# Loads and weight preparation in another order in a fused adaLN, attention and mixture-of-experts kernel

## The edit

The loads of query and key weights go ahead of those of value and output weights, into other buffers. The modulation, its gates and the split of the query weights move into iterations -2 and -1 of the pipeline, the fold of the value weights into the steps of iteration 0, and the preparation of the biases into iteration 1. The expert weights are loaded later, in sixteen pieces through two staging buffers, and piece j is split in iteration j + 2, its high part in step 5 and its low part in step 7. The diff, cut:

```diff
+        stage = [h2_late[:, :, :].rearrange("p b t -> p (b t)")[:, k * F:(k + 1) * F] for k in range(2)]
...
+        wq_sb, wk_sb, wv_sb, wo_sb = [q_t[k // 2][:, :, :].rearrange("p h t -> p (h t)")[:, k % 2 * HD:(k % 2 + 1) * HD]
+                                      for k in range(4)]
+        wvt_sb, wvo_sb = [k_t[1][:, :, :].rearrange("p h t -> p (h t)")[:, k * HD:(k + 1) * HD] for k in range(2)]
...
-        def expert_weights(n, h):
-
-            e = n * E // 2 + h // 2
-            staged, hi, lo = (k_t, w1_hi, w1_lo) if h % 2 == 0 else (q_t, w2_hi, w2_lo)
...
+        PIECE_FROM, HI_AT, LO_AT = 2, 5, 7
+
+        def expert_piece(n):
+
+            j = n - PIECE_FROM
+            if not 0 <= j < 2 * E:
+                return None
+            e = j // 2
+            hi, lo = ((w1_hi, w1_lo), (w2_hi, w2_lo))[j % 2]
+            return j, hi[:, e * F:(e + 1) * F], lo[:, e * F:(e + 1) * F]
...
-            sp.dma_start(roped[0][:, 2, :], wv.rearrange("m h d -> m (h d)")).then_inc(S["wv_in"], 16)
-            sp.dma_start(roped[0][:, 3, :].rearrange("p (h m) -> p h m", h=H),
-                         wo.rearrange("h d m -> d h m")).then_inc(S["wv_in"], 16)
-            sp.dma_start(roped[0][:, 0, :], wq.rearrange("m h d -> m (h d)")).then_inc(S["w_in"], 16)
-            sp.dma_start(roped[0][:, 1, :], wk.rearrange("m h d -> m (h d)")).then_inc(S["w_in"], 16)
+            sp.dma_start(wq_sb, wq.rearrange("m h d -> m (h d)")).then_inc(S["wq_in"], 16)
+            sp.dma_start(wk_sb, wk.rearrange("m h d -> m (h d)")).then_inc(S["wk_in"], 16)
             sp.dma_start(cos_sb[:, :, :], rope_cos.rearrange("(t p) d -> p t d", p=P)).then_inc(S["const_in"], 16)
             sp.dma_start(sin_sb[:, :, :], rope_sin.rearrange("(t p) d -> p t d", p=P)).then_inc(S["const_in"], 16)
+            sp.dma_start(wv_sb, wv.rearrange("m h d -> m (h d)")).then_inc(S["wv_in"], 16)
+            sp.dma_start(wo_sb.rearrange("p (h m) -> p h m", h=H), wo.rearrange("h d m -> d h m"))\
+                .then_inc(S["wv_in"], 16)
...
-            for k in range(2):
-                mine = slice(k * E // 2, (k + 1) * E // 2)
-                sp.dma_start(k_t[k][:, :, :].rearrange("c h t -> c (h t)").rearrange("c (e f) -> c e f", f=F),
-                             w1[mine].rearrange("e c f -> c e f")).then_inc(S[f"w_ex_in{k}"], 16)
-                sp.dma_start(q_t[k][:, :, :].rearrange("c h t -> c (h t)").rearrange("c (g m) -> c g m", m=M),
-                             w2[mine].rearrange("e (j p) m -> p (e j) m", p=P)).then_inc(S[f"w_ex_in{k}"], 16)
...
+            def load_piece(j):
+
+                e = j // 2
+                wait(sp, "ex_split", j - 1)
+                if j % 2 == 0:
+                    sp.dma_start(stage[j % 2], w1[e]).then_inc(S[f"w_ex_in{j % 2}"], 16)
+                else:
+                    sp.dma_start(stage[j % 2].rearrange("p (k m) -> p k m", m=M),
+                                 w2[e].rearrange("(k p) m -> p k m", p=P)).then_inc(S[f"w_ex_in{j % 2}"], 16)
+            for j in range(2):
+                load_piece(j)
...
+            for b in range(2, NB):
+                parity = b % 2
+
+                sp.wait_ge(S["x2_done"], 2 * (b - 1))
+                sp.wait_ge(S[f"ga_in{parity}"], 16 * (b // 2))
+                sp.dma_start(ga_b[parity][:, :], mod_dram[b:b + 1, 0:M].broadcast_to([P, M]))\
+                    .then_inc(S[f"ga_in{parity}"], 16)
+                if b < 2 * E:
+                    load_piece(b)
...
# ScalarE
+            nc.scalar.preload_act_table_set("natural_log_exp_and_others")
...
+            def value_weights(h):
+
+                if h == 1:
+                    act.wait_ge(S["wvt_done"], 1)
+                    nc.scalar.activation(wvt_sb, UN[1][:, :], ACT.Copy).then_inc(S["wvt_ready"], 1)
+                elif h == 3:
+                    act.wait_ge(S["wvo_done"], 1)
+                    nc.scalar.activation(wvo_sb, UN[1][:, :], ACT.Copy, scale=WS).then_inc(S["wvo_scaled"], 1)
+                elif h == 6:
+                    act.wait_ge(S["wvo_scaled"], 1)
+                    nc.scalar.activation(wvo_hi[:, :], wvo_sb, ACT.Copy).then_inc(S["wvo_hi_done"], 1)
...
-                    if isinstance(n, int) and n in (0, 1):
-                        staged, hi, _ = expert_weights(n, h)
-                        wait(act, f"w_ex_in{n}", 32)
-                        nc.scalar.activation(hi, staged, ACT.Copy, scale=WS).then_inc(S["ex_hi_done"], 1)
...
+                    if n == -1 and h in (1, 2):
+                        query_weights(h - 1)
+                    if n == 0:
+                        value_weights(h)
+                    if h == HI_AT and expert_piece(n):
+                        j, hi, _ = expert_piece(n)
+                        wait(act, f"w_ex_in{j % 2}", 16 * (j // 2 + 1))
+                        nc.scalar.activation(hi, stage[j % 2], ACT.Copy, scale=WS).then_inc(S["ex_hi_done"], 1)
...
# VectorE
-                    if isinstance(n, int) and n in (0, 1):
-                        staged, hi, lo = expert_weights(n, h)
-                        wait(dve, "ex_hi_done", H * n + h + 1)
-                        nc.vector.scalar_tensor_tensor(out=lo, in0=staged, scalar=WS, in1=hi, op0=ALU.mult,
+                    if h == LO_AT and expert_piece(n):
+                        j, hi, lo = expert_piece(n)
+                        wait(dve, "ex_hi_done", j + 1)
+                        nc.vector.scalar_tensor_tensor(out=lo, in0=stage[j % 2], scalar=WS, in1=hi, op0=ALU.mult,
                                                        op1=ALU.subtract).then_inc(S["ex_split"], 1)
+                    if n == 0 and h == H - 1:
+                        value_weights()
...
+                if n == -2:
+                    modulation()
+                elif n == -1:
+                    query_weights()
+                    gates()
+                    dve.wait_ge(S["const_in"], 32)
+                elif n == 1:
+                    biases()
...
# TensorE
+            def value_weights(h):
+
+                if h == 0:
+                    pe.wait_ge(S["wv_in"], 32)
+                    for g in range(H):
+                        ins = nc.tensor.transpose(UN[1][:, g * P:(g + 1) * P], wv_sb[:, g * D:(g + 1) * D], ident[:, :])
+                    ins.then_inc(S["wvt_done"], 1)
+                elif h == 2:
+                    pe.wait_ge(S["wvt_ready"], 1)
+                    for g in range(H):
+                        ins = nc.tensor.matmul(UN[1][:, g * M:(g + 1) * M], wvt_sb[:, g * M:(g + 1) * M],
+                                               wo_sb[:, g * M:(g + 1) * M], start=True, stop=True)
+                    ins.then_inc(S["wvo_done"], 1)
...
+                elif h == H_AT:
+                    pe.wait_ge(S["wvo_scaled"], 1)
...
+                    if n == 0:
+                        value_weights(h)
```

More of the change, by code:

```diff
@@ L240, in adaln_block @@
         OP = [ps(f"pv{k}", [P, 512]) for k in range(2)]
-        names = """w_in c_in wv_in const_in x_in0 x_in1 ga_in0 ga_in1 consts_ready ones_ready silu_done ct_done
+        names = """wq_in wk_in c_in wv_in const_in x_in0 x_in1 ga_in0 ga_in1 consts_ready ones_ready silu_done ct_done
             ct_ready mod_done mod_copied guard_done mod_stored wvt_done wvt_ready wvo_done hi_done
@@ L250, in adaln_block @@
             scored gapped gap_exp w_den_done first_weight chose counted_a counted second_weight rows_tagged place_e_done place_k_done
-            place_ready table_step tail_filled0 tail_filled1 gates_in b_turned b_ready w_ex_in0 w_ex_in1
+            place_ready table_step gates_in b_turned b_ready w_ex_in0 w_ex_in1
             ex_hi_done ex_split b_in tile_in0 tile_in1 tile_in2 tile_in3 tile_in4 tile_in5
@@ L303, in adaln_block @@
         HH = H // 2
-        def expert_weights(n, h):
-            e = n * E // 2 + h // 2
-            staged, hi, lo = (k_t, w1_hi, w1_lo) if h % 2 == 0 else (q_t, w2_hi, w2_lo)
-            flat = staged[n][:, :, :].rearrange("c h t -> c (h t)")
-            return flat[:, (h // 2) * F:(h // 2 + 1) * F], hi[:, e * F:(e + 1) * F], lo[:, e * F:(e + 1) * F]
+        PIECE_FROM, HI_AT, LO_AT = 2, 5, 7
[6 more added lines that the diff above has]
+            return j, hi[:, e * F:(e + 1) * F], lo[:, e * F:(e + 1) * F]
         def cap(v, most):
@@ L411, in _ @@
                         .then_inc(S[f"x_in{parity}"], 16)
[L413 to L420, removed]
+            def load_piece(j):
[8 more added lines that the diff above has]
+                load_piece(j)
+            sp.wait_ge(S["iota_done"], 26)
+            for k in range(SPARE):
+                r0 = E * REGION + k * TILE
+                sp.dma_start(x_rows[r0:r0 + TILE, :].rearrange("(p s) c -> p s c", p=P), filler[:, :, :])\
+                    .then_inc(S["filled"], 16)
+            for b in range(2, NB):
[6 more added lines that the diff above has]
+                    load_piece(b)
             first_rows, fetch = entries(sp, 1, "early")
```

(98 more changed lines are left out.)

## The computation

```python
# x (32, 256, 128), c (32, 128), wmod (128, 768), wq, wk, wv (128, 8, 128), wo (8, 128, 128)
mod = (silu(c) @ wmod).reshape(32, 6, 1, -1)
sa, ca, ga, sb, cb, gb = (mod[:, k] for k in range(6))
ga, gb = (sign(g) * maximum(abs(g), 0.25) for g in (ga, gb))    # sign(0) is 1
h = layernorm(x) * (1 + ca) + sa
q, k, v = (einsum('bim,mhd->bhid', h, w) for w in (wq, wk, wv))
q, k = rope(rmsnorm(q)), rope(rmsnorm(k))
p = softmax(causal(einsum('bhid,bhjd->bhij', q, k) / 128))
x = x + ga * einsum('bhim,hmd->bid', einsum('bhij,bhjd->bhid', p, v), wo)
h = layernorm(x) * (1 + cb) + sb
scores = softmax(h @ Wr + br)                  # the 2 best experts of each token
weights = softmax(where(in_best_2, scores, -inf))
y = einsum('bted,edc->btec', gelu(einsum('btc,ecd->bted', h, W1) + b1), W2) + b2
out = x + gb * einsum('bte,btec->btc', weights, y)
```

## The kernel as it stood

| what | value |
|---|---|
| time before, median of 3 runs | 1134.27 us (1133.82 to 1135.17) |
| profiled execution: its own time, span | 1135.2 us, 1133.4 us |
| busy share of the span: PE, DVE, ACT, POOL | 91%, 81%, 86%, 74% |
| chain that ended last, by engine | PE 84%, POOL 4%, ACT 4%, issue 3%, DVE 3%, DMA 2% |
| PE busy in 40 slices of 28.3 us, in tenths | 3689999999999999999999999999989999999500 |
| ACT busy in the same slices | 3899999999999999999999999999779999999333 |
| granted TensorE clock in the same slices | 9999999999999999999999999999999999999855 |
| DMA traffic in the first four slices | 284, 101, 52, 3 GB/s |

### Profiler output for the unedited kernel

How to read it: one execution, slowest core, us unless ns; L and a number is a source line. 1 busy time by engine, 2 the same in 40 slices (tenths; PEclk the granted TensorE clock), 3 DMA queues, 4 the chain that set the end, 5 groups by cost and what they waited for, 6 DMA issues and landing times.

```text
span 1133.4 us, 27499 instructions
## 1 busy us (share of the span) xinstructions
PE 1027.5 (91%) x7462; PEld 796.0 (70%) x7462; DVE 914.3 (81%) x2636; ACT 971.2 (86%) x3519; POOL 838.5 (74%) x1198
## 2 busy tenths in 40 slices
PE   3689999999999999999999999999989999999500
PEld 2258888888888888888888888888865555588400
DVE  2888889888888888888888888888766987778544
ACT  3899999999999999999999999999779999999333
POOL 2565667878788887788887878887747778788744
PEclk9999999999999999999999999999999999999855
DMA  9310000000000000000000000000044333320175
GB/s 284 101 52 3 4 5 14 13 15 16 14 16 16 16 15 14 16 13 16 18 14 16 15 14 16 15 16 15 16 121 127 110 96 111 93 80 28 43 253 191
DMA packets 50791, 58.16 MB, mean 51 GB/s; under 512 B 7868, under 2 KB 38703, under 8 KB 50644
## 3 DMA queue, kind: packets, MB, share of 16 engines
q1 hardware_dynamic: 33492, 35.37, 10.5%
q0 software_dynamic: 8704, 16.87, 4.6%
q10 hardware_dynamic: 8448, 4.20, 1.2%
HBM read 33.21 MB, written 24.23 MB: 51 GB/s over the span
## 4 chain that ended last, share of the span: by engine, by line
PE 84%; POOL 4%; ACT 4%; issue 3%; DVE 3%; DMA 2%; SPq 0%; POOLq 0%; ACTq 0%; DVEq 0%
PE unit L1142 21%; PE unit L1220 10%; PE pv L1162 6%; PE pv L1163 5%; PE pv L1165 5%; PE scores L1183 5%; PE scores L1182 5%; PE scores L1180 5%; PE scores L1181 2%; PE down L2042 2%; PE down L2044 2%; PE down L2043 2%; PE up L2010 2%; PE up L2009 2%; PE up L2011 2%
## 5 line engine op out<-in xcount | busy, mean ns | idle before, releaser
L719 ACT ACTIVATE squares<-unit 128x128 f32<-128x128 f32 x1024 | 272.5, 297 | 3.2 <-PE unit L1142 3.2
L545 POOL TENSOR_TENSOR roped<-roped,rope_b 128x512 f32<-128x512 f32 x128 | 166.1, 1298 | 90.8 <-DVE rope_b L1035 87.2
L719 ACT ACTIVATION_READ_ACCUMULATOR squares<-unit 128x1 f32 x1024 | 230.1, 229 | 0.0
L1018 DVE TENSOR_TENSOR roped<-unit,cos_sb 128x512 f32<-128x512 f32 x256 | 174.6, 682 | 45.8 <-ACT squares L719 45.2
L1482 POOL DMA_INDIRECT y_rows<-y_out,place_y x144 | 167.8, 1165 | 44.0 <-issue 35.4
L1035 DVE TENSOR_TENSOR rope_b<-unit,sin_sb 128x512 f32<-128x512 f32 x256 | 174.1, 680 | 0.0
L695 ACT ACTIVATE probs<-scores,rr 128x256 f32<-128x256 f32 x256 | 122.6, 479 | 56.5 <-PE scores L1183 31.1
L1220 PEld LDWEIGHTS unit<-ident,roped 128*128 128x128 f32 x1024 | 117.5, 141 | 32.7 <-ACT k_t L738 13.8
L987 DVE SCALAR_TENSOR_TENSOR acc<-pv,den,acc 128x128 f32<-128x128 f32 x448 | 139.0, 341 | 0.4
L1220 PE MATMUL unit<-ident,roped 128*128 128x128 f32 x1024 | 134.7, 275 | 2.4 <-POOL roped L545 2.0
L553 POOL TENSOR_TENSOR roped<-roped,rr 128x1024 f32<-128x1024 f32 x64 | 122.1, 1907 | 9.7 <-DVE roped L1044 9.0
(11 more groups left out here) (303 smaller groups left out, 2984.5 us busy)
## 6 DMA issues: line engine op xcount, KB each, us to landing
shared<-y_rows SPq DMA_DIRECT2D x16, 512.0 KB, 5.8
x_all<-in_L_attn_x SPq DMA_DIRECT2D x32, 128.0 KB, 2.1
out_x<-sums ACTq DMA_DIRECT2D x16, 256.0 KB, 3.2
rope_b<-x_rows SPq DMA_DIRECT2D x13, 258.0 KB, 2.8
tile_x<-x_rows SPq DMA_DIRECT2D x12, 258.0 KB, 3.2
y_rows<-y_out,place_y POOLq DMA_INDIRECT x144
x_rows<-filler SPq DMA_DIRECT2D x16, 129.0 KB, 4.0
k_t<-in_L_ffn_W SPq DMA_DIRECT2D x2, 1024.0 KB, 10.2
```

What stands on the lines that cost most here:

```text
L545: pool.tensor_tensor(out=roped[parity][:, u, heads], in0=roped[parity][:, u, heads], in1=rope_b[:, u % 2, heads], op=ALU.add).then_inc(S[" ...
L719: nc.scalar.activation(squares[:, c * D:(c + 1) * D], UN[0][:, c * D:(c + 1) * D], ACT.Square, accum_out=ssq[parity][:, u * H + c:u * H + ...
L1018: nc.vector.tensor_tensor(out=roped[parity][:, u, heads].rearrange("p (g c) -> p g c", c=D // 2), in0=UN[0][:, heads].rearrange("p (g c) - ...
```

## On the chip

Change in run time: -1.5%.

| | before | after |
|---|---|---|
| median | 1134.09 us (1133.82 to 1135.2, 8 runs) | 1117.69 us (1116.6 to 1118.3, 7 runs) |
| profiled execution: its own time, span | 1135.2 us, 1133.4 us | 1116.84 us, 1115.0 us |
| busy share of PE, DVE, ACT, POOL | 91%, 81%, 86%, 74% | 92%, 83%, 87%, 75% |

The change makes the kernel faster by 16.4 us: the ratio is 0.9852 with a 95% interval of 0.9841 to 0.9863.

What follows compares the result with a forecast made beforehand. A chain of loads, preparation and rotary work was taken to bound the first 70 us, TensorE the rest. The terms -14.5 - 4 + 1.5 = -17, with iteration 0 even, took 1134.3 to 1117 us, range 1108 to 1126 us.

Steps and rivals of the forecast that it cites:

- the start: Before iteration 0: the first query product should start near 14.5 us instead of 29.02, 14.5 us saved.
- the query weights landing 3.7 us sooner: At the start: two 0.5 MB loads leave the front, about 3.7 us at 284 GB/s, landing near 9.5 us.
- the eight expert splits: Iteration 0, VectorE: eight splits of 0.69 us lie on the chain, so removing them takes out 5.5 us.
- the fold for about as much: Iteration 0 takes in 3.79 us on TensorE, transposes and copies; counted even against the splits, at worst 3 us of loss.
- eight ScalarE copies taken out: Iteration 1, bound by ScalarE, loses 8 x 0.64 = 5.1 us there; counted as 4 us for TensorE's other waits.
- sixteen copies and splits: Sixteen later iterations each get a 0.64 us copy and a 0.69 us split; allowed 0.1 us each, 1.5 us in all.
- waits for TensorE's value products: Between 100 and 500 us VectorE waited 29.5 us for these; the pieces should mostly fit in there.
- other idle time: Between 100 and 500 us: unsized idle time besides the waits for scores and value products, also room for the pieces.
- The strongest way to the other side: Later iterations: each piece delays TensorE by 0.64 + 0.69 us, 21 us, fold 3 us more: 1140 us; chance of slower 0.05.

## Looking back

### Why the prediction was right

The forecast was 1117 us and the kernel took 1117.69 us, 16.4 us less than before.

**The main cause is the start.** The first query product begins at 13.86 us instead of 29.02, 15.2 us earlier, and that lead is kept to the end of attention (the last sequence is normalized at 749.5 instead of 766.2 us). The forecast said 14.5 us earlier, from the query weights landing 3.7 us sooner and the fold of the value weights no longer standing ahead of the first normalization. Two runs take these apart. With the value weights loaded first again and all else as after, the first product came 3.03 us later and the kernel took 1121.3 us. With the fold put back ahead of the pipeline it came at 29.41 us and the kernel took 1130.26 us, although the query weights were still loaded first. So the order of the queues carries the gain, and the load order adds 3 us only once the fold has moved. The landing came 3.7 us sooner as forecast (12.94 to 9.25 us), but partly by luck: the load order gives 3.03 us of it, and the other 0.66 us come because ScalarE now waits for the query weights alone and no longer for the key weights too. The path is visible in the run with the fold put back: ScalarE takes the logarithm of the first normalization at 22.46 us, behind the fold's copies, where the kernel after does it at 7.06 us; ScalarE stands idle for 9.30 us ahead of those copies, and GpSimd for 15.65 us until what follows the logarithm. The Trainium skill, in "TensorE: Matmul & The Clock Gate", the table at the head of the page, calls the queues of ScalarE, VectorE and GpSimd strictly first in, first out; the trace agrees, with those 15.4 us between the two places of the same instruction.

**Iteration 0: the sum was nearly right, both of its terms were wrong.** The forecast took the eight expert splits for 5.5 us on the chain and the fold for about as much, and called it even; measured is 17.85 us before and 18.74 us after, 0.9 us longer. With only the splits taken out of iterations 0 and 1 (the expert weights moved to later iterations, the rest as before), iteration 0 went from 17.85 to 17.04 us: they were worth 0.8 us, not 5.5. With the fold in it iteration 0 took 1.7 us more (18.74 us), not 5; as TensorE ran at its higher level in the middle of it and at the lower throughout in the run without the fold, these 1.7 us are not the fold's price at one level. The step that failed was to read the chain of waits as a price. It listed most of the splits on the chain with 0.60 us each, but beside it lay a second ring (product on TensorE, squares on ScalarE, rotation on VectorE, next product), and with the splits gone VectorE works 3.2 us less in iteration 0, waits 2.2 us more for squares (9.8 against 7.6 us), and the iteration ends 0.8 us earlier. That ring is as long as it is in part because TensorE was at the lower of its two levels (1.2 GHz): two products later the same half of the buffer is filled again after 4.11 us there, and after 3.47 us in the kernel after, where the product ran at 2.4 GHz. What the splits are worth at the higher level no run shows.

**Iteration 1 was mis-sized, and the clock took part of it.** The forecast counted 4 us for eight ScalarE copies taken out; the kernel after saves 1.5 us there (20.06 to 18.60), and the run with the splits taken out alone 2.9 us (17.12 us). The difference of these two lies in the first step. The first product and the eight transposes behind it take 2.94 us in the kernel after, where matmuls of 512 columns start 0.42 us apart (1.2 GHz; the granted clock reads 0.50 from 32.60 to 36.40 us), and 1.52 us in the run with the splits taken out alone, where they start 0.216 us apart (2.4 GHz). TensorE has no wait in this step in either, so these 1.4 of the 1.5 us are the clock; the last step of the fold, a subtraction of 1.22 us on VectorE that falls into the same step, did not hold it up. The kernel before also began the iteration at the lower level, for less long: its first step took 2.32 us. Outside this step both kernels without the splits are 2.1 us shorter than before. The forecast called the iteration bound by ScalarE, but VectorE was as full (19.37 and 19.30 of 20.03 us). So the splits of iteration 1 were worth 2.1 us, not 4, and the kernel after gave 0.6 us of that back to the clock. The clock fell at 30.5 us, after an idle stretch of 2.2 us on TensorE ahead of 29.13 us, and came back at about 36.4 us, in a stretch of products and transposes nearly without gaps. The Trainium skill, in "TensorE: Matmul & The Clock Gate", Part 1, says that "the default state is throttled, and activity releases the throttle"; the trace agrees in that the level fell behind the idle stretch and rose in the busy one.

**The pieces cost nothing.** The forecast allowed 1.5 us for sixteen copies and splits. Ten iterations with pieces take 245.80 us in the kernel after, ten without 245.70, and ten of the kernel before 245.80, although VectorE is busy for 10.7 us more. The forecast was right that VectorE and ScalarE had room and TensorE had no wait of its own, but on VectorE it named the wrong wait. It pointed at waits for TensorE's value products, and those shrank only from 17.5 to 15.9 us over ten iterations; the waits for ScalarE's squares, which it had among "other idle time", shrank from 12.4 to 2.8 us. ScalarE's waits for scores went from 8.3 to 3.8 us.

From iteration 2 on the kernel after is even 1.0 us shorter, as is the run with the expert weights moved alone (698.3 against 699.3 us), while the run that keeps the splits in iterations 0 and 1 is not (699.2). In the kernel before TensorE waits 0.7 us for GpSimd at 71.63 us, in iteration 2; the kernel after has no such wait there. That it is a backlog of the splits is argued from this.

The sum of the measured steps, start, iteration 0, iteration 1 and the rest, is -15.2 + 0.9 - 1.5 - 1.0 = -16.8 us up to the last normalization; the medians differ by 16.4. The forecast was -14.5 + 0 - 4 + 1.5 = -17. The total is that close by luck: iteration 1 (2.5 us too much gain) and the stretch behind it (2.5 us too much loss) cancel, and so do the start (0.7 us too little gain) and iteration 0 (0.9 us too little loss). Most of the gain, the 15 us at the start, was foreseen with its reason.

**The strongest way to the other side** was 1140 us, from in-order queues that leave no room for the pieces. The ten iterations of 245.8 us with pieces, as long as those without, rule it out.

**Each half of the change alone gives less.** With the new start alone, and the expert weights loaded at the beginning and split in iterations 0 and 1 as before, the kernel took 1126.92 us: ScalarE reached its first expert copy before the weights had landed and waited 8.78 us, and of the 15.8 us won at the start iterations 0 and 1 lost 9.7 again (25.79 and 21.84 us against 17.85 and 20.06). With the expert weights moved alone it took 1129.15 us. The gains are 7.9 and 5.7 us, together 13.6, against 16.4 for both at once; that the whole is more than its parts is not shown, since the three ratios are known to 1.2, 1.9 and 1.9 us.

### What to carry to other kernels

Preparation that is not needed for the first step of a pipeline should not stand ahead of it in any in-order queue that the first step uses; with the loads moved and the fold still first the first product came no earlier (29.41 against 29.02 us). Work removed from a chain is worth its duration only if no second chain lies just below it, so look for the ring that the engines would wait on without it before taking a row's duration as gain, and at which clock level TensorE runs it: eight splits of 0.69 us gave 0.8 us. Work that must be done sometime is free in a stretch where one engine is full and the others wait for it: 1.4 us of copies and splits in each iteration changed ten iterations by 0.1 us at most.

### What was not expected of the hardware

The granted clock of a window can read 1.00 while TensorE runs at its lower level: in the run with the pieces alone, iteration 0 shows 1.00 from 29.06 to 46.10 us, but its 512-column matmuls start 0.42 us apart and take 612 to 634 ns in the mean, where iteration 1 has 0.216 us and 380 ns. The kernel after reads 1.00 from 13.86 to 21.00 us with such matmuls 0.42 us apart, and 0.50 at the same spacing from 32.60 to 36.40 us. The start times of neighbouring matmuls tell the level more surely than the column. The fold's sixteen matmuls took 3.79 us in the kernel before, 3.01 us with the value weights loaded first and 2.05 us in the kernel after; the next matmuls of 512 columns start 0.42 us apart in the first two and 0.216 us in the last.
